# Two-layer graph convolution with layer norm: the last two chunks of the last block run in two row pieces

### What is the reference?

```python
def graph_conv(feats, adj, W, b):
    agg = adj @ feats
    return relu(concatenate([feats, agg], -1) @ W + b)

h   = graph_conv(x, adj, W1, b1)
g   = relu(graph_conv(h, adj, W2, b2) + h)
out = layernorm(x + g, axis=-1, eps=1e-5)
```

### What does the change do?

The last block's chunks 14 and 15 are taken out of the chunk loop and run for rows 0 to 255 (piece 0) and then for rows 256 to 511 (piece 1), with Relu, residual, transposes, statistics, inverse root, normalization and stores per piece. For that, the last block's TensorE code is written behind the loop. The tiles of the last block are transposed into two PSUM tensors in turn; each engine normalizes one tile of a piece, and the stores are 128 KB each, two issued by SyncE and two by ScalarE. In every block, h and x are summed in one pass at chunk 13, once they have landed; the residual then is one addition instead of two operations, the inner max(., 0) being left out, since both terms are at least zero.

```diff
@@ -46,6 +46,10 @@
     ROWS_READY_AT = ROWS_AT + RING + 1
     NORM_AT = ROWS_READY_AT + 2
     STORE_AT = 9
+    RESIDUAL_AT = 13
+    LAST = BLOCKS - 1
+    PIECE_AT = CHUNKS - 2
+    PIECE = BLOCK // 2
     with ExitStack() as ctx:
         def sb(name, shape, dt=F32, where=ctx):
@@ -115,8 +119,12 @@
         z_lo_ready = sem("z_lo_ready")
         half_done = sem("half_done")
         act_ready = sem("act_ready")
-        sum_ready = sem("sum_ready")
         resid_ready = sem("resid_ready")
+        both_ready = sem("both_ready")
+        piece_done = sem("piece_done")
+        piece_relu_ready = sem("piece_relu_ready")
+        piece_ready = sem("piece_ready")
+        tile_norm_ready = [sem(f"tile_norm_ready{j}") for j in range(TILES)]
         turned = sem("turned")
         stats_ready = sem("stats_ready")
         pair_ready = sem("pair_ready")
@@ -142,6 +150,10 @@
         def h_split(b):
             return 2 * b + 1
+
+        def tail_tile(j):
+
+            return (rows[1], rows[0])[j % 2][:, j, :]
         block = ctx.enter_context(nc.Block())
@@ -220,9 +232,13 @@
             load_block(1, 0, first=True)
             with sp.Fori(1, BLOCKS) as b:
                 load_block(1, b)
-            store_rows(BLOCKS - 1)
             for pair in range(2):
-                sp.wait_ge(out_stored[pair], 16 * BLOCKS)
+                j = pair * PAIR
+                sp.wait_ge(tile_norm_ready[j], 1)
+                sp.dma_start(out[LAST, pair, :, 0, :],
+                             norm[pair][:, 0, :]).then_inc(out_stored[pair], 16)
+            for pair in range(2):
+                sp.wait_ge(out_stored[pair], 16 * (LAST + PAIR))
         @block.scalar
@@ -283,8 +299,24 @@
                 act.wait_ge(act_ready, HALVES * (b + 1))
                 feat_high(act_t[:], h_split(b))
+            def evacuate_piece(piece):
+                at = slice(piece * PIECE, (piece + 1) * PIECE)
+                for half in range(HALVES):
+                    act.wait_ge(piece_done, HALVES * piece + half + 1)
+                    nc.scalar.activation(act_t[:, half, at], acc[:, half, at], ACT.Relu,
+                                         bias=bias2[:, half:half + 1]).then_inc(piece_relu_ready, 1)
+
+            def normalize_tile(piece):
+                j = piece * PAIR + 1
+                act.wait_ge(shift_ready, LAST + piece + 1)
+                nc.scalar.activation(norm[piece][:, 1, :], tail_tile(j), ACT.Identity,
+                                     bias=shift[:, j:j + 1],
+                                     scale=rstd[:, j:j + 1]).then_inc(tile_norm_ready[j], 1)
+                act.wait_ge(tile_norm_ready[j], 1)
+                act.dma_start(out[LAST, piece, :, 1, :],
+                              norm[piece][:, 1, :]).then_inc(out_stored[piece], 16)
+
             def normalize(b):
-
                 act.wait_ge(shift_ready, b + 1)
                 for j in range(PAIR):
                     at = slice(PAIR + j, PAIR + j + 1)
@@ -348,8 +380,10 @@
             split_block(1, 0, first=True)
             with act.Fori(1, BLOCKS) as b:
                 split_block(1, b)
-            evacuate(1, BLOCKS - 1)
-            normalize(BLOCKS - 1)
+            for piece in range(2):
+                evacuate_piece(piece)
+            for piece in range(2):
+                normalize_tile(piece)
         @block.vector
@@ -380,17 +414,62 @@
                 dve.wait_ge(feat_hi_ready, n + 1)
                 low(feat_lo[:], src, feat_hi[:]).then_inc(feat_lo_ready, 1)
+            def add_residuals(b):
+                dve.wait_ge(res_landed, 2 * 16 * (b + 1))
+                nc.vector.tensor_tensor(out=res_h[:], in0=res_h[:], in1=res_x[:],
+                                        op=ALU.add).then_inc(both_ready, 1)
+
             def residuals(b):
-                dve.wait_ge(res_landed, 2 * 16 * (b + 1))
+                dve.wait_ge(both_ready, b + 1)
                 for half in range(HALVES):
                     dve.wait_ge(act_ready, HALVES * blocks_before(1, b) + half + 1)
                     nc.vector.tensor_tensor(out=act_t[:, half, :], in0=act_t[:, half, :],
-                                            in1=res_h[:, half, :], op=ALU.add).then_inc(sum_ready, 1)
-                    dve.wait_ge(sum_ready, HALVES * b + half + 1)
-                    nc.vector.scalar_tensor_tensor(out=act_t[:, half, :], in0=act_t[:, half, :],
-                                                   scalar=0.0, in1=res_x[:, half, :], op0=ALU.max,
-                                                   op1=ALU.add).then_inc(resid_ready, 1)
+                                            in1=res_h[:, half, :], op=ALU.add).then_inc(resid_ready, 1)
+
+            def residuals_piece(piece):
+                at = slice(piece * PIECE, (piece + 1) * PIECE)
+                dve.wait_ge(both_ready, LAST + 1)
+                for half in range(HALVES):
+                    dve.wait_ge(piece_relu_ready, HALVES * piece + half + 1)
+                    nc.vector.tensor_tensor(out=act_t[:, half, at], in0=act_t[:, half, at],
+                                            in1=res_h[:, half, at], op=ALU.add).then_inc(piece_ready, 1)
+
+            def stats_piece(piece):
+
+                at = slice(piece * PAIR, (piece + 1) * PAIR)
+                dve.wait_ge(turned, 2 * LAST + piece + 1)
+                for j in range(piece * PAIR, (piece + 1) * PAIR):
+                    nc.vector.bn_stats(stats[:, j, :], tail_tile(j)).then_inc(stats_ready, 1)
+                dve.wait_ge(stats_ready, TILES * LAST + PAIR * (piece + 1))
+                nc.vector.tensor_tensor(out=mean[:, at], in0=stats[:, at, 1], in1=stats[:, at, 4],
+                                        op=ALU.add).then_inc(pair_ready, 1)
+                nc.vector.tensor_tensor(out=diff[:, at], in0=stats[:, at, 1], in1=stats[:, at, 4],
+                                        op=ALU.subtract).then_inc(pair_ready, 1)
+                nc.vector.scalar_tensor_tensor(out=spread[:, at], in0=stats[:, at, 2],
+                                               scalar=EPS * D, in1=stats[:, at, 5], op0=ALU.add,
+                                               op1=ALU.add).then_inc(pair_ready, 1)
+                dve.wait_ge(pair_ready, 3 * (LAST + piece + 1))
+                nc.vector.scalar_tensor_tensor(out=diff[:, at], in0=diff[:, at], scalar=0.25,
+                                               in1=diff[:, at], op0=ALU.mult,
+                                               op1=ALU.mult).then_inc(mean_ready, 1)
+                nc.vector.tensor_scalar(mean[:, at], mean[:, at], 0.5, None,
+                                        ALU.mult).then_inc(mean_ready, 1)
+                dve.wait_ge(mean_ready, 2 * (LAST + piece + 1))
+                nc.vector.scalar_tensor_tensor(out=var_eps[:, at], in0=spread[:, at],
+                                               scalar=1.0 / D, in1=diff[:, at], op0=ALU.mult,
+                                               op1=ALU.add).then_inc(eps_ready, 1)
+
+            def normalize_piece(piece):
+                at = slice(piece * PAIR, (piece + 1) * PAIR)
+                j = piece * PAIR
+                dve.wait_ge(rstd_ready, LAST + piece + 1)
+                nc.vector.scalar_tensor_tensor(out=shift[:, at], in0=mean[:, at], scalar=-1.0,
+                                               in1=rstd[:, at], op0=ALU.mult,
+                                               op1=ALU.mult).then_inc(shift_ready, 1)
+                nc.vector.tensor_scalar(norm[piece][:, 0, :], tail_tile(j), mean[:, j:j + 1],
+                                        rstd[:, j:j + 1], ALU.subtract,
+                                        ALU.mult).then_inc(tile_norm_ready[j], 1)
             def normalize(b):
                 for j in range(TILES):
@@ -444,6 +523,8 @@
                         weights_low(3)
                     if c == SELF_AT - 1:
                         feat_low(feat_raw[:], self_split(layer, b))
+                    if layer == 1 and c == RESIDUAL_AT:
+                        add_residuals(b)
                 if layer == 1 and not first:
                     dve.wait_ge(out_stored[0], 16 * b)
@@ -466,28 +547,38 @@
             split_block(1, 0, first=True)
             with dve.Fori(1, BLOCKS) as b:
                 split_block(1, b)
-            residuals(BLOCKS - 1)
-            normalize(BLOCKS - 1)
+            for piece in range(2):
+                residuals_piece(piece)
+            for piece in range(2):
+                stats_piece(piece)
+            for piece in range(2):
+                normalize_piece(piece)
         @block.gpsimd
         def _(pool):
             nc.gpsimd.memset(minus_half[:], -0.5).then_inc(minus_half_ready, 1)
             pool.wait_ge(minus_half_ready, 1)
-            with pool.Fori(0, BLOCKS) as b:
+            with pool.Fori(0, LAST) as b:
                 pool.wait_ge(eps_ready, b + 1)
```

(53 more changed lines are left out.)

### What did one profiled run look like?

How to read it: one execution, slowest core, us unless ns; L and a number is a source line. 1 busy time by engine, 2 the same in 40 slices (tenths; PEclk the granted TensorE clock), 3 DMA queues, 4 the chain that set the end, 5 groups by cost and what they waited for, 6 DMA issues and landing times.

```text
span 812.0 us, 10571 instructions
## 1 busy us (share of the span) xinstructions
PE 795.6 (98%) x3712; PEld 666.6 (82%) x3712; DVE 413.6 (51%) x445; ACT 348.8 (43%) x358; POOL 8.4 (1%) x13
## 2 busy tenths in 40 slices
PE   6999999999999999999999999999999999999995
PEld 6988888888888888888888888888888888888884
DVE  6753444545345453445544456463555656355562
ACT  6644435444344443435444344443434444443441
POOL 0000000000000000000000000000000000000000
PEclk9999999999999999999999999999999999999998
DMA  8665556546565555655547566576666647666630
GB/s 276 228 193 201 187 203 210 196 162 196 192 214 199 158 200 186 206 207 184 200 173 256 183 229 242 172 249 220 232 215 227 247 166 250 212 232 228 232 134 26
DMA packets 47501, 164.89 MB, mean 203 GB/s; under 512 B 5504, under 2 KB 6144, under 8 KB 47488
## 3 DMA queue, kind: packets, MB, share of 16 engines
q1 hardware_dynamic: 47488, 164.72, 59.5%
HBM read 156.31 MB, written 8.39 MB: 203 GB/s over the span
## 4 chain that ended last, share of the span: by engine, by line
issue 99%; POOL 0%; POOLq 0%; ACT 0%; ACTq 0%; DVE 0%
POOL rstd L479 0%; POOLq L477 0%; ACT norm L291 0%; ACTq L50 0%; POOLq L479 0%; DVE shift L419 0%; POOL minus_half L475 0%; POOLq L620 0%
## 5 line engine op out<-in xcount | busy, mean ns | idle before, releaser
L358 DVE TENSOR_TENSOR chunk_lo<-raw,chunk_hi 128x1024 fp32r<-128x1024 f32 (+1 forms) x265 | 322.2, 1220 | 370.1 <-ACT chunk_hi L235 365.4
L235 ACT ACTIVATE chunk_hi<-raw 128x1024 fp32r<-128x1024 f32 x263 | 278.9, 1060 | 419.5 <-PE acc L490 415.7
L488 PE MATMUL acc<-chunk_hi,z_hi 128*128 128x512 f32 x512 | 199.9, 390 | 0.0
L490 PE MATMUL acc<-chunk_hi,z_lo 128*128 128x512 f32 x512 | 199.3, 389 | 0.0
L488 PE MATMUL acc<-chunk_hi,y_hi 128*128 128x512 f32 x512 | 199.3, 389 | 0.0
L489 PE MATMUL acc<-chunk_lo,y_hi 128*128 128x512 f32 x512 | 199.3, 389 | 0.0
L489 PE MATMUL acc<-chunk_lo,z_hi 128*128 128x512 f32 x512 | 199.2, 389 | 0.0
L490 PE MATMUL acc<-chunk_hi,y_lo 128*128 128x512 f32 x512 | 199.2, 389 | 0.0
L490 PEld LDWEIGHTS acc<-chunk_hi,y_lo 128*128 128x128 f32 x512 | 96.1, 188 | 20.2
L490 PEld LDWEIGHTS acc<-chunk_hi,z_lo 128*128 128x128 f32 x512 | 96.1, 188 | 20.1
L489 PEld LDWEIGHTS acc<-chunk_lo,z_hi 128*128 128x128 f32 x512 | 96.2, 188 | 19.8
(11 more groups left out here) (44 smaller groups left out, 332.8 us busy)
## 6 DMA issues: line engine op xcount, KB each, us to landing
raw<-adj_t SPq DMA_DIRECT2D x256, 512.0 KB, 3.4
feat_raw<-x_t SPq DMA_DIRECT2D x8, 512.0 KB, 4.1
h_t<-act_t SPq DMA_DIRECT2D x8, 512.0 KB, 4.8
feat_raw<-h_t SPq DMA_DIRECT2D x8, 512.0 KB, 6.1
res_h<-h_t SPq DMA_DIRECT2D x8, 512.0 KB, 5.6
res_x<-x_t SPq DMA_DIRECT2D x8, 512.0 KB, 7.1
out<-norm SPq DMA_DIRECT2D x16, 256.0 KB, 2.1
raw<-x_t SPq DMA_DIRECT2D x7, 512.0 KB, 4.9
```

The lines of the kernel that those rows point to most:

```text
L235: nc.scalar.activation(chunk_hi[c % RING][:], raw[c % RING][:], ACT.Copy).then_inc(hi_ready, 1)
L358: return nc.vector.tensor_tensor(out=out_lo, in0=src, in1=hi.bitcast(F32), op=ALU.subtract)
L488: nc.tensor.matmul(dst, sh, mh, start=start, stop=False)
L490: return nc.tensor.matmul(dst, sl, mh, start=False, stop=stop)
```

### How fast was the old version?

| | |
|---|---|
| time, median of 3 runs (lowest, highest) | 814.45 us (814.09, 815.12) |
| the profiled execution's own time | 814.05 us |
| its span in the profile | 812.0 us |
| TensorE busy | 795.6 us (98%) |
| VectorE busy | 413.6 us (51%) |
| ScalarE busy | 348.8 us (43%) |
| mean granted TensorE clock | 0.995 of full speed |
| last block's four residual passes, 128x512 | 0.68 to 0.69 us each, from 801.07 to 803.82 us |
| one 128x1024 pass on VectorE (chunk_lo) | 1.22 us |
| stores of the result (256 KB each), issue to landing | median 2.1 us |

### Faster or slower?

About level: a run takes 0.33% less time than it did.

The changed kernel takes 811.75 us (median of 6 runs, 811.36 to 812.35), beside 814.57 us (6 runs, 814.09 to 815.12) for the kernel before: 2.8 us less, ratio 0.9967 with a 95% interval of 0.9958 to 0.9977. The profiled execution took 811.94 us, with a span of 810.1 us.

The account below looks back on a forecast made before the run. TensorE was taken to bound the kernel up to the last block's last product, with a serial tail of 10.4 us behind it. The terms summed to -1.5 us, giving 812.9 us, between 812.1 and 814.0.

Parts of the forecast that it names:

- last products, at 256 columns: Last block's products: 24 matmuls of 512 columns become 48 of 256, starting 0.12 us apart; +0.3 us.
- last Relu and residual: Behind the last product: Relu 0.69 to 0.5 us, two 0.69 us residual passes become one of about 0.4; -1.2 us.
- transposes and statistics: After the last residual: two transposes instead of four, about -0.1 us; small operations behind the statistics paid twice, about +0.5 us.
- GpSimd's inverse root: In the serial tail: no saving of its own claimed; the last root comes at about 807.1 us instead of 807.7.
- normalization: Behind the last inverse root: one tile per engine instead of two saves 0.45 us.
- stores: End of the last block: two queues, 128 KB instead of 256 KB each, half the data already leaving; about -0.5 us.
- The early sum's extra 1.2 us pass per block: Summing h and x in every block falls where VectorE idles; zero.
- The way to slower that was named: Last block's TensorE code outside the loop, or ScalarE's first transfers: a 3 us stall would give 816.2 us; no chance given.

### Why was the prediction wrong?

**The direction and the mechanism were right; the sum was too small.** I predicted 812.9 us, 1.5 us less than before, in a range that went down to 812.1 us; 811.75 us was measured, 2.8 us less. The main cause of the measured 2.8 us is the serial stretch from the first product of chunk 14 of the last block to the end of the span, called the tail here. It fell from 16.0 to 13.9 us, because the work behind the last product is done for half as many rows at the end and with one residual pass fewer; a second profile of the changed kernel shows the same 13.9 us. Of those 2.1 us the prediction had 1.5; the terms that it mis-sized are below, and another 0.4 us was saved outside the tail, where it had put nothing.

**Its parts, taken one at a time.** With only the early sum of h and x the tail is 15.2 us; with only the pieces, the residual still in two passes, 14.4 us; with both, 13.9 us. With everything but the split of the last two chunks' products it is 14.3 us. So the pieces carry most of it (1.7 of 2.1 us), the early sum adds 0.5 us to them (0.8 us by itself, since its pass is then twice as wide), and 0.4 us of the pieces' share hangs on splitting the products.

**Term by term** (the column "found" compares the traces of the kernel before and of the changed kernel over the tail; var_eps is the variance that the inverse root is taken of):

| step on the chain, in us | predicted | found | how |
|---|---|---|---|
| last products, at 256 columns | +0.3 | +0.30 | 5.61 to 5.91, from the first of chunk 14 |
| last Relu and residual | -1.2 | -1.25 | 2.22 to 0.97, product's end to last addition's end |
| transposes and statistics | +0.4 | +0.19 | 2.76 to 2.95, on to the end of the last var_eps |
| GpSimd's inverse root | 0 | -0.31 | 1.09 to 0.78, on to the root's end |
| normalization | -0.45 | -0.33 | 1.26 to 0.93, on to the last engine's end |
| stores | -0.5 | -0.72 | 3.07 to 2.35, on to the end of the span |
| sum | -1.45 | -2.12 | 16.0 to 13.9 |

**The step that failed first: a pass whose cost was taken as fixed.** The prediction halved the columns of VectorE's and ScalarE's passes and left the inverse root on GpSimd as it was. GpSimd's power operation took 0.70 us for 128x2 and 1.01 us for 128x4, and it stands alone on the chain. In a kernel that takes it over four columns again, the step from the last variance to the shift behind the root took 1.12 us instead of 0.81: 0.3 us (that kernel lost 18 us elsewhere, so its tail alone is compared). The Trainium skill, "GPSIMD Engine Reference", section 3.1, gives about 2.6 cycles per element for GpSimd, measured with an elementwise add of two tensors. With the clock of 1.2 GHz from section 1 of the same page that makes 4 ns for two columns, an estimate. The trace differs, with 0.3 us for two columns of a power, and the measurement decides.

**The second: transposes and statistics.** The prediction said that the small operations behind the statistics would be paid twice, for +0.5 us, and that two transposes instead of four would save 0.1 us. The small operations cost more: from the start of the first statistics to the end of the last variance it is 2.2 us before and 3.0 us after, +0.8. The transposes saved more: the first piece's ran while the last addition was still to come, so the first statistics, which had waited 0.53 us for TensorE, started 0.08 us before that addition had ended, -0.6. The two errors, 0.3 and 0.5 us, have opposite signs; that this row misses by only 0.2 us is luck. With the last two chunks' products whole again, six of the eight transposes fell behind the last additions and the statistics waited again (0.20 us).

**The third: the stores.** -0.5 us was predicted and -0.7 us found. Issuing them from two queues is worth 0.3 us of it: with all four stores issued by SyncE this step took 2.7 us instead of 2.4. A store of 128 KB landed 1.8 to 1.9 us after its issue, one of 256 KB in the last block 2.2 us. The Trainium skill, "DMA: Bandwidth & Descriptors", section "Anatomy of one DMA — SWDGE (gpsimd) path", puts most of such a time down to a part that does not depend on the bytes; it speaks of transfers issued by GpSimd. These stores, issued by SyncE and ScalarE, agree with it: half the bytes took off 0.3 to 0.4 us and no more.

**The one row that missed the other way: the normalization.** -0.45 us was predicted for one tile per engine instead of two, and -0.33 found. ScalarE issues the first of its two stores until 807.14 us and starts the last tile at 807.19, 0.34 us behind the start of the shift. It was 0.20 us in the kernel before and with all stores on SyncE. So the second queue costs 0.14 us here, and the tail as a whole was 13.9 us with it and 14.1 us without.

**What was set to zero, and was not.** Ahead of the tail, from the first y_lo pass (13.18 us before, 13.59 after) to chunk 14, the kernel took 782.81 us before and 782.62 us after. The difference, 0.03 us per block of layer 1, arises within 2.6 us of products behind the transposes done in that block. It is there in the kernels that have the code of the pieces and absent with the early sum alone, so the early sum is not its cause; what causes it stays open. Outside the profiled span an execution took 2.02 us before and 1.83 to 1.85 us after, on average; all variants had 1.79 to 1.86 us, those with only one half of the change too. That is another 0.2 us, and its cause is open as well. The early sum's extra 1.2 us pass per block was rightly set to zero: with the early sum alone that same stretch took 782.82 us.

**What stays open.** The tail, the stretch ahead of it and the time outside the span make 2.1 + 0.2 + 0.2 = 2.5 us. The medians differ by 2.8 us, and by 2.7 us in a second comparison. The interval of the measured ratio reaches from 1.9 to 3.4 us, so it does not separate 2.5 from 2.8, and with only the pieces the same sum comes out above the measured difference (2.1 against 1.8 us). The first y_lo pass started between 13.2 and 14.2 us in the eight profiles, so the start alone moves from profile to profile by up to 1.0 us. What follows it, the time outside the span included, took 800.87 us in the profile before and 798.35 and 798.38 us in two of the changed kernel: 2.5 us again. So the rest, if it is more than scatter, should lie in the start; that was not shown.

**The range and the rival.** The range's lower end allowed 0.8 us beyond the middle, and the misses, nearly all on the same side, made 1.15 us. The way to slower that was named, a stall of 3 us for 816.2 us (on top of 812.9 it would be 815.9), where the last block's code leaves the loop or where ScalarE first issues a transfer, did not come: the products ran on at 0.12 us through chunk 14, and ScalarE's first store of the result was issued 0.04 us after the tile was ready.

### What carries over to other kernels?

When the last piece of a serial tail gets narrower, every pass in it has to be priced again by its own rows, whatever its engine (here GpSimd's root was left out); a pass that is left at its old price hides a gain. Here splitting the last tiles paid twice: the passes behind the last product got narrower, and steps between them (transposes, half the stores) moved under work that ran anyway. An operand sum that depends only on data loaded early was free where its engine idled, and was worth the pass that it took off the chain and the step to it: 0.8 us for a pass of 0.69 us, 0.5 us for one of 0.43. ScalarE issued its store ahead of its next pass, so the gain of a second queue was net of that delay.

### What did the runs show of the hardware that was not expected?

- GpSimd's power operation: 0.70 us for 128x2, 1.01 us for 128x4.
- Two small tiles allocated ahead of y and z went with 396 instead of 389 ns per 512-column matmul, 48.43 instead of 47.14 us per block of layer 1, and 20.8 us in all (832.24 against 811.48 us), in code of TensorE that was otherwise the same and at the same granted clock. That their place in SBUF is the cause was not tested by itself.
- ScalarE started its next pass only behind the store that it issued: the issue took 0.39 us, and the last normalization began 0.34 us behind the start of the shift instead of 0.20.
- The part of an execution outside the span fell from 2.02 to about 1.8 us in every variant of the kernel, whichever half of the change it had.
